# Two transformer blocks on one core: half of x, the large weights and the tap folding move from the setup program into the turning program

## The diff under test

The setup program loads the first four of the eight batches of x, and works out the statistics of the first 16 subtiles (a quarter). The other four batches, value, w1, w2, b2 and the projection weights with their taps are issued by SyncE at the start of the turning program (the last ones were issued by ScalarE before). Quarters two to four of the statistics are worked out in rounds of the turning program, each with its own two powers on GpSimd; the taps are folded by GpSimd in its rounds 12 to 15. Logits and the top 8 are written to their final tensors directly, without the copies from `lg` and `top8`.

```diff
@@ -262,14 +262,13 @@
                     gu_raw=until_experts("gu_raw", [P, 6, DIM]),
                     down_raw=until_experts("down_raw", [P, FFN]),
                 )
-                setup_pass(nc, w, x, key, value, norm_scale, wg, bg, w1, b1, w2, b2,
-                           Wq, Wk, Wv, Wb, conv_q, conv_k, conv_v, rms_w, Wo, w_gate, w_up, w_down)
+                setup_pass(nc, w, x, key, norm_scale, wg, bg, b1, rms_w, Wo, w_gate, w_up, w_down)
                 f.update(
                     xsT=until_experts("xsT", [P, TOKENS]),
                     logits=until_experts("logits", [P, NSUB, EXPERTS]),
                     top=until_experts("top", [P, NSUB, 8]),
                 )
-                turn_pass(nc, w, f)
+                turn_pass(nc, w, f, x, value, w1, w2, b2, Wq, Wk, Wv, Wb, conv_q, conv_k, conv_v)
                 tokens_pass(nc, w, f)
...
-                for b in range(BATCH):
+                for b in range(BATCH // 2):
                     sp.dma_start(acc[:, 8 * b:8 * b + 8, :],
                                  x[b, :, :].rearrange("(j p) d -> p j d", p=P)).then_inc(x_loaded[b], 16)
-                sp.dma_start(w["value"][:, :, :], value.rearrange("(c p) d -> p c d", p=P)).then_inc(w["late"], 16)
-                sp.dma_start(w1_raw[:, :, :], w1.rearrange("e h f -> h e f")).then_inc(w["late"], 16)
-                sp.dma_start(w["w2"][:, :, :], w2.rearrange("e i h -> i e h")).then_inc(w["late"], 16)
-                sp.dma_start(w["b2"][:, :], b2).then_inc(w["late"], 16)
...
-                for i, m in enumerate((Wq, Wk, Wv)):
-                    act.dma_start(qkv_raw[:, i, :], m).then_inc(act_loaded, 16)
-                for i, m in enumerate((conv_q, conv_k, conv_v)):
-                    act.dma_start(taps[:, i, :, :].rearrange("p c t -> p (c t)"),
-                                  broadcast_rows(m.rearrange("c a t -> (c a t)"), P)).then_inc(act_loaded, 16)
-                act.dma_start(wb_raw[:, :], Wb).then_inc(act_loaded, 16)
...
-                pool.wait_ge(act_loaded, conv_loads)
-                for i in range(3):
-                    for t in range(TAPS):
-                        pool.tensor_tensor(w["conv"][:, i, t, :], qkv_raw[:, i, :], taps[:, i, :, t],
-                                           ALU.mult).then_inc(folded, 1)
-                pool.tensor_copy(w["wb"][:, :, :],
-                                 wb_raw[:, :].unsqueeze(2).to_broadcast([P, HEADS, HD])).then_inc(folded, 1)
                 pool.wait_ge(half_set, 1)
             @block.vector
             def _(dve):
-                for b in range(BATCH // 2):
+                for b in range(BATCH // PARTS):
                     dve.wait_ge(x_loaded[b], 16)
                     for j in range(NSUB // BATCH * b, NSUB // BATCH * (b + 1)):
                         dve.bn_stats(st[:, j, :], acc[:, j, :]).then_inc(counted, 1)
-                dve.wait_ge(counted, HALF_SUBS)
+                dve.wait_ge(counted, PART_SUBS)
                 chain = Chain(dve, stats_chain, 0)
-                mean, rs, rr = (w[name][:, 0:HALF_SUBS] for name in ("mean", "rs", "rr"))
-                variance(dve, chain, st[:, 0:HALF_SUBS, :], mean, var[:, :], diff[:, :], tmp[:, :])
+                mean, rs, rr = (w[name][:, 0:PART_SUBS] for name in ("mean", "rs", "rr"))
+                variance(dve, chain, st[:, 0:PART_SUBS, :], mean, var[:, :], diff[:, :], tmp[:, :])
...
+PARTS = 4
+PART_SUBS = NSUB // PARTS
+PART_TILES = TILES // PARTS
...
+            @block.sync
+            def _(sp):
+                for b in range(BATCH // 2, BATCH):
+                    sp.dma_start(acc[:, 8 * b:8 * b + 8, :],
+                                 x[b, :, :].rearrange("(j p) d -> p j d", p=P)).then_inc(w["x_loaded"][b], 16)
+                sp.dma_start(w["value"][:, :, :], value.rearrange("(c p) d -> p c d", p=P)).then_inc(w["late"], 16)
+                sp.dma_start(w["w1_raw"][:, :, :], w1.rearrange("e h f -> h e f")).then_inc(w["late"], 16)
+                sp.dma_start(w["w2"][:, :, :], w2.rearrange("e i h -> i e h")).then_inc(w["late"], 16)
+                sp.dma_start(w["b2"][:, :], b2).then_inc(w["late"], 16)
+                for i, m in enumerate((Wq, Wk, Wv)):
+                    sp.dma_start(qkv_raw[:, i, :], m).then_inc(conv_loaded, 16)
+                for i, m in enumerate((conv_q, conv_k, conv_v)):
+                    sp.dma_start(taps[:, i, :, :].rearrange("p c t -> p (c t)"),
+                                 broadcast_rows(m.rearrange("c a t -> (c a t)"), P)).then_inc(conv_loaded, 16)
+                sp.dma_start(wb_raw[:, :], Wb).then_inc(conv_loaded, 16)
             @block.vector
             def _(dve):
-                def rows_scales(half):
-                    cols = slice(HALF_SUBS * half, HALF_SUBS * half + HALF_SUBS)
+                def rows_scales(part):
...
+                def later_stats(t, u):
+                    st = w["st"]
+                    for part in range(1, PARTS):
+                        begun = PART_TILES * (part - 1)
+                        cols = slice(PART_SUBS * part, PART_SUBS * part + PART_SUBS)
+                        rs = w["rs"][:, cols]
+                        for b in (2 * part, 2 * part + 1):
+                            if t != (0 if part == 1 else begun + b % 2 - 1):
+                                continue
+                            dve.wait_ge(w["x_loaded"][b], 16)
+                            for j in range(NSUB // BATCH * b, NSUB // BATCH * (b + 1)):
+                                dve.bn_stats(st[:, j, :], acc[:, j, :]).then_inc(counted, 1)
+                        if t == begun + 1:
+                            dve.wait_ge(counted, PART_SUBS * part)
+                            variance(dve, chain, st[:, cols, :], w["mean"][:, cols], var[:, :], diff[:, :], tmp[:, :])
+                            dve.tensor_scalar(diff[:, :], var[:, :], EPS, None, ALU.add).then_inc(late_to_root, 1)
+                        if t == begun + 2:
+                            dve.wait_ge(late_rooted, 2 * part - 1)
+                            chain.step(dve.tensor_tensor(tmp[:, :], var[:, :], rs, ALU.mult))
+                            chain.step(dve.tensor_tensor(tmp[:, :], tmp[:, :], rs, ALU.mult))
+                            dve.tensor_scalar(tmp[:, :], tmp[:, :], EPS, None, ALU.add).then_inc(late_to_root, 1)
+                        if t == begun + 3:
+                            dve.wait_ge(late_rooted, 2 * part)
+                            chain.step(dve.tensor_tensor(w["rr"][:, cols], var[:, :], rs, ALU.mult))
+                            rows_scales(part)
...
-                    wait_free(dve, lg_done, t, 1)
+                    logits = f["logits"][:, SUBS * t:SUBS * t + SUBS, :]
                     z = zl[:, :, 0:2 * (DIM + EXPERTS)].rearrange("p a (b k) -> p a b k", b=2)
                     for a in range(2):
                         last = dve.tensor_tensor(zx[u][:, 2 * a:2 * a + 2, :], z[:, a, :, 0:DIM],
                                                  xm[u][:, 2 * a:2 * a + 2, :], ALU.mult)
                         last.then_inc(z_read, 1)
-                        dve.tensor_tensor(lg[u][:, 2 * a:2 * a + 2, :], z[:, a, :, DIM:],
+                        dve.tensor_tensor(logits[:, 2 * a:2 * a + 2, :], z[:, a, :, DIM:],
                                           w["bg"][:, :].unsqueeze(1).to_broadcast([P, 2, EXPERTS]),
                                           ALU.add).then_inc(z_read, 1)
                     dve.wait_ge(z_read, 4 * (t + 1))
                     dve.tensor_reduce(l2[u][:, :], zx[u][:, :, :], AX, ALU.add).then_inc(l2_ready, 1)
                     for j in range(SUBS):
-                        last = dve.max(top[u][:, j, :], lg[u][:, j, :])
-                    chain.step(last)
-                    dve.tensor_copy(f["logits"][:, bass.ds(SUBS * t, SUBS), :], lg[u][:, :, :]).then_inc(lg_done, 1)
-                    chain.step(dve.tensor_copy(f["top"][:, bass.ds(SUBS * t, SUBS), :], top[u][:, :, :]))
+                        dve.max(f["top"][:, SUBS * t + j, :], logits[:, j, :]).then_inc(top_done, 1)
...
-                    half = w["minus_half"][:, 0:1].to_broadcast([P, HALF_SUBS])
-                    if t == 4:
-                        pool.wait_ge(late_to_root, 1)
-                        pool.tensor_tensor(w["rs"][:, HALF_SUBS:], diff[:, :], half, ALU.pow).then_inc(late_rooted, 1)
-                    if t == 5:
-                        pool.wait_ge(late_to_root, 2)
-                        pool.tensor_tensor(var[:, :], tmp[:, :], half, ALU.pow).then_inc(late_rooted, 1)
-                written_out(TILES, [(1, invert), (0, late_root)])
+                    half = w["minus_half"][:, 0:1].to_broadcast([P, PART_SUBS])
+                    for part in range(1, PARTS):
+                        begun = PART_TILES * (part - 1)
+                        cols = slice(PART_SUBS * part, PART_SUBS * part + PART_SUBS)
+                        if t == begun + 1:
```

(68 more changed lines are left out.)

## What the kernel has to compute

```python
x = inputs                                     # (8, 1024, 128)
xn = layernorm(x)
# attention over 512 fixed key and value rows
w = xn @ key.T
w = w / sqrt(sum(w*w, -1)) * sqrt(512)
a = gelu(w) @ value
# 16 experts, top 4 by logits; xn is scaled by its mean square first
xr = xn * rsqrt(mean(xn*xn) + 1e-5) * norm_scale
gates = softmax over the top 4 of (xr @ wg + bg)
e = xn + sum_e gates[e] * (clipped_glu(xr @ w1[e] + b1[e]) @ w2[e] + b2[e])
x = x + a + e
# second block: projections with a 4-tap causal convolution per channel,
# a chunked delta rule, and a feed-forward part with fp4 rounding
xn = layernorm(x)
x = x + delta(silu(conv4(xn @ Wq)), ..., sigmoid(xn @ Wb)) @ Wo + fp4_ffn(xn)
```

## Where the time went without the edit

| what | before |
|---|---|
| median of 3 runs | 1572.5 us (1570.75 to 1573.77) |
| span of the profiled execution (no other time of it is given) | 1571.9 us |
| mean granted TensorE clock | 0.937 |
| busy: TensorE, VectorE, ScalarE, GpSimd | 84%, 83%, 56%, 11% |
| setup program | to about 31 us |
| turning program | about 31 to 137 us |
| TensorE busy, 31 to 64 us | 20.85 of 33 us, clock 0.80 |
| TensorE busy, 100 to 142 us | 37.09 of 42 us, clock 1.00 |

### Its profile

One profiled execution on the slowest core, in us unless ns is written; L12 is line 12 of the kernel. 1 busy time (PEld: TensorE's weight loads), 2 busy tenths in 40 slices (PEclk: granted clock), 3 DMA queues, 4 the chain that ended last, 5 costly groups with the idle time before them and its releaser, 6 DMA issues. The chain is left out here.

```text
span 1571.9 us, 37812 instructions
## 1 busy us (share of the span) xinstructions
PE 1317.8 (84%) x13575; PEld 993.8 (63%) x13575; DVE 1307.0 (83%) x2878; ACT 887.1 (56%) x1651; POOL 174.0 (11%) x110
## 2 busy tenths in 40 slices
PE   2689979999999999999969999327777776788887
PEld 1566756777777777777757777225444444566666
DVE  4776539999999999999968898378788883899996
ACT  1575338877777777777747777202122111667664
POOL 2410000100000000000022222200000000211221
PEclk9899989999999999999979999659799999899998
DMA  8000013344344433344413554622222001011110
GB/s 242 1 1 1 7 35 105 119 127 119 119 115 122 122 121 118 123 118 122 120 28 109 158 154 137 234 93 84 84 84 84 31 30 64 27 61 60 60 60 21
DMA packets 122266, 142.31 MB, mean 91 GB/s; under 512 B 8768, under 2 KB 78752, under 8 KB 121120
## 3 DMA queue, kind: packets, MB, share of 16 engines
q1 hardware_dynamic: 117712, 134.52, 28.2%
q10 hardware_dynamic: 4432, 6.08, 1.1%
HBM read 106.49 MB, written 34.08 MB: 89 GB/s over the span
## 5 line engine op out<-in xcount | busy, mean ns | idle before, releaser
L1215 ACT ACTIVATE glu_a<-moe_a,b1s 128x512 f32<-128x512 f32 x256 | 176.1, 688 | 121.0 <-DVE a_lo L1292 67.1
L1268 DVE TENSOR_TENSOR glu_a<-glu_a,gate_row 128x512 f32<-128x512 f32 x256 | 174.6, 682 | 0.0
L1113 PE MATMUL moe_a<-x_hi,w_hi 128*128 128x512 f32 x256 | 129.5, 506 | 5.2 <-DVE w_lo L1277 5.2
L1292 DVE TENSOR_TENSOR a_lo<-glu_a,a_hi 128x512 fp32r<-128x512 f32 x192 | 130.8, 682 | 1.4 <-PE moe_y L1143 1.4
L1191 ACT ACTIVATE a_hi<-glu_a 128x512 fp32r<-128x512 f32 x192 | 120.5, 627 | 2.2 <-DVE glu_a L1268 2.0
L1114 PE MATMUL moe_a<-x_lo,w_hi 128*128 128x512 f32 x256 | 100.8, 394 | 0.0
L1115 PE MATMUL moe_a<-x_hi,w_lo 128*128 128x512 f32 x256 | 100.7, 393 | 0.0
L1115 PE MATMUL moe_b<-x_hi,w_lo 128*128 128x512 f32 x256 | 100.5, 392 | 0.0
L1114 PE MATMUL moe_b<-x_lo,w_hi 128*128 128x512 f32 x256 | 100.4, 392 | 0.0
L1260 DVE SCALAR_TENSOR_TENSOR glu_a<-glu_a,keyT 128x512 f32<-128x512 f32 x128 | 100.2, 783 | 0.1
L1113 PE MATMUL moe_b<-x_hi,w_hi 128*128 128x512 f32 x256 | 100.3, 392 | 0.0
(11 more groups left out here) (284 smaller groups left out, 3329.6 us busy)
## 6 DMA issues: line engine op xcount, KB each, us to landing
gate_row<-gate_scratch SPq DMA_DIRECT2D x256, 256.0 KB, 3.2
kq_in<-kq_scratch SPq DMA_DIRECT2D x8, 1024.0 KB, 7.6
acc<-in_L_attn_inputs SPq DMA_DIRECT2D x8, 512.0 KB, 10.6
kq_scratch<-q_out SPq DMA_DIRECT2D x16, 256.0 KB, 2.9
xq_scratch<-qT SPq DMA_DIRECT2D x16, 256.0 KB, 2.0
v_scratch<-v_out SPq DMA_DIRECT2D x16, 256.0 KB, 2.3
k_scratch<-k_out SPq DMA_DIRECT2D x16, 256.0 KB, 2.8
k_rows_scratch<-k_rows SPq DMA_DIRECT2D x16, 256.0 KB, 3.2
```

The lines of the kernel that those rows point to most:

```text
L1113: pe.matmul(bank[:, :], w1_hi[:, e, s, :], hi, start=True, stop=False)
L1215: act.activation(glu_a[e % 4][:, :], ps_a[u][:, :], ACT.Gelu_apprx_sigmoid, bias=w["b1"][:, 0, e:e + 1]).then_inc(a_glu, 1)
L1268: dve.tensor_tensor(a, a, gate_row[e % 4][:, :], ALU.mult).then_inc(weighted, 1)
L1292: dve.tensor_tensor(a_lo[i % 2][:, :], glu_a[e % 4][:, :], a_hi[i % 3][:, :], ALU.subtract)\
```

## On the chip

The edit saved 1.0% of the run time.

| what | before | after |
|---|---|---|
| median | 1572.0 us (1570.75 to 1573.77, 4 runs) | 1559.7 us (1554.37 to 1560.32, 4 runs) |
| profiled execution's own time | not given | 1559.36 us |
| its span | 1571.9 us | 1557.4 us |
| mean granted TensorE clock | 0.937 | 0.930 |
| turning starts | 31.32 us | 15.02 us |

The ratio of the times is 0.9899, with a 95% interval of 0.9875 to 0.9922: 12 to 20 us faster, and 12.3 us by the medians. The change gained 16.3 us ahead of the turning program and 1.3 us in it, and delta starts 18.0 us earlier. The span is only 14.5 us shorter, because the last two programs, delta and finish, took 3.5 us longer in this execution.

A forecast was written before the change was run, and what follows sets the result against it. The prediction took SyncE's issuing of the last load, b2, to set the end of setup while VectorE idled. Turning 15.3 us earlier, with rounds at +0 us, gave 1572.5 - 15.3 = 1557 us, range 1551.5 to 1562.

The forecast's parts named there:

- Start of turning: End of the setup program: with SyncE no longer ending last, turning starts near 16 us, 15.3 us earlier.
- Rounds: Turning rounds: added statistics, variance and roots (8.4 us) cancel against shorter GpSimd powers (4.6 us) and hidden waits: +0 us.
- Copies of logits and top 8: Turning rounds: the two copies taken out lie beside GpSimd's inversion and bring nothing.
- The moved loads: Turning program: loads take 26 us from fifth x issue to b2 landing near 42 us, before first scoring near 47 us.
- the way to a slower kernel: Early turning rounds: moved loads come too late and stall by more than 15.3 us, ending near 1576 us; slower 0.03.
- Later programs just shift: Programs after turning: they only start earlier, with no gain or loss of their own forecast.

## Looking back

### Why the prediction was right, and where its terms were off

The forecast was 1557 us, 15.3 us less than before, with all of it from an earlier start of the turning program and nothing from its rounds, in each of which one tile of x is centred, transposed and scaled. Measured was a median of 1559.7 us, a ratio of 0.9899 (0.9875 to 0.9922), 12.3 us less by the medians. On another chip the same change gained 19.4 us by the medians (0.9874, 0.9825 to 0.9923), so 15.3 us is within what was measured both times. The mechanism was right. That the total came so near is in part luck: in the profiles the programs up to delta gained 18.0 us, 2.7 us more than forecast, and the last two lost 3.5 us, where nothing was forecast.

**Main cause.** The setup program used to end when SyncE had issued its last load, b2, at 30.87 us, with VectorE idle for 7.44 us. Issuing half of x and the large weights one program later took that end away, and the turning program starts at 15.02 us instead of 31.32 us, 16.3 us earlier. It is the condition for everything else. With all loads issued in setup again, and the rest of the change kept, turning started at 31.47 us and the time could not be told from that of the kernel before (ratio 0.9993, 0.9978 to 1.0008), while VectorE idled for 13.32 us.

**The gain needs all three parts, in an order.** They are the moved loads, statistics of a quarter of x in setup instead of a half, and the folding of the taps (with its seven loads) moved out of setup. Each part moves the end of setup to the next engine in line:

| kernel | what ends setup | turning starts |
|---|---|---|
| before | SyncE issuing b2 | 31.32 us |
| loads moved alone | VectorE, half statistics behind the fourth block of x | 24.80 us |
| and quarter statistics | GpSimd folding taps, at 20.34 us; VectorE ends at 19.20 us | 20.69 us |
| and folding moved (the change) | VectorE, quarter statistics and copies | 15.02 us |

(The start of one and the same kernel differed by 0.5 to 0.8 us between two profiles.) So the loads alone gave 6.5 us of the 16.3, the quarter statistics 4.1 us more, and the folding 5.7 us more; without the loads the other two moved the start not at all. The 5.7 us belong to the seven loads on ScalarE, which kept VectorE waiting 3.60 us for its first root, and to the folding together.

**The terms of the forecast.**

- Start of turning. Forecast 16 us, measured 15.02 us. The four x issues were put at half the time of eight, 8.3 us; they took 4.98 us, which lay off the path. From the variance to the last copy 6 us were forecast and 4.8 us measured (9.61 to 14.41 us). I had cut too little for the folding beside it: with the folding put back into setup, the same stretch took 9.4 us, of which 3.3 us was a longer wait for ScalarE, so an estimate of 6.1 us without that. The boundary, 0.5 us, measured 0.60 us.
- Rounds. Forecast plus or minus nothing, measured 1.3 us less. From the first centring to the ninth they took 49.29 us (49.20 us before), from there to the sixteenth 42.03 us (42.72 us), and the rest is the end of the program. The added 16 statistics and two more sequences of variance and roots, 8.4 us by the forecast, were to be paid for by the shorter powers on GpSimd (4.6 us) and by waits on TensorE (about half of 8.4 us). Both held: from the sum of the squared norm to the scaling the 16 rounds took 34.8 us in all and now take 29.6 us, most of the drop in the two rounds that had held a long power (4.67 and 3.64 us, now 1.81 us each), and VectorE's waits for TensorE ahead of the product of the squared norm fell from 13.6 to 9.3 us.
- Copies of logits and top 8. That taking them out brings nothing was nearly right: in a usual round it takes 1.81 us from the start of the norm's sum to the scaling (103.59 to 105.40 us), and took 1.86 us.
- The moved loads. They were feared as the way to a slower kernel, and they stall nothing in the changed kernel. They were to land near 42 us, since from the issue of the fifth block of x to the landing of b2 the kernel before was read to take 26 us. Its trace has 29.6 us there; in the changed kernel it was 21.0 us, and b2 landed at 36.0 us, 9.7 us after its issue. The misreading changed nothing, with the first scoring at 46 us. The timeline of the kernel after shows SyncE's issue of b2, the statistics of the fifth block of x in round 3, and the first scoring; neither of the two readers waits for a load:

```profile
26.31 5.72 SPq L530 DMA_DIRECT2D b2s<-in_L_ffn_b  x1
...
35.68 1.64 DVE L562 BATCH_NORM_STATS2 st<-acc 128x6 f32<-128x128 f32 x8
...
46.11 3.62 PE L738 MATMUL first_w<-xsT,keyT 128*128 128x512 f32 x4
```

With the loads moved alone, however, a wait of 3.42 us for the fifth block of x stood in round 0: there the first round needs a block that has only just been issued. The quarter split avoids it, since the second quarter of x is loaded in setup.

- "Later programs just shift". This is the term that the profiles bear out least. Up to the start of delta the kernel is 18.0 us ahead (1001.15 to 983.17 us), more than forecast; delta and finish give 3.5 us back. Two profiles of the kernel before already differ by 2.8 us there, 568.12 and 570.95 us from the start of delta to the last instruction. In four profiles of kernels with moved loads it was 571.3 to 574.2 us, and with all loads in setup 568.0, 568.1 and 571.0 us. That this part varies by itself is shown. But each of the four with moved loads is longer than each of the three without, so the change may also add a microsecond or two to it. Three of those four ran on one chip and two of the three on another, so the runs do not tell the change from the chip, and this is left open.

### What to carry to other kernels

A program boundary waits for the slowest engine, and the issuing of loads counts as work: look at what ends last ahead of each boundary, and move issues that nobody needs yet into the next program. When one engine's end is taken away, read off the next one before counting the gain; here the loads alone gave 6.5 us of 16.3, and the other parts alone nothing. Look at who reads a moved load first: a block of x read in the very round in which it was issued cost a wait of 3.42 us, and one issued three rounds ahead cost none.

### What the runs showed of the hardware

**VectorE and GpSimd slow each other, by kind of instruction.** When the folding was put back into setup, a 128x16 product of two tensors that ran beside it took 0.49 us, and the reciprocal ahead of it 0.25 us. In the kernel after, with GpSimd idle, the timeline has for the same two:

```profile
11.56 0.25 DVE L378 RECIPROCAL rs<-diff 128x16 f32<-128x16 f32 x1 [0.28 <-ACT diff L340]
11.85 0.18 DVE L379 TENSOR_TENSOR stat_tmp<-var,rs 128x16 f32<-128x16 f32 x1
```

The product takes 0.18 us, and the reciprocal is the same. A tensor with a scalar takes 0.17 us there and 0.44 us beside the folding; eight 128x128 statistics take 1.64 us in either case. The Trainium skill, "SBUF — State Buffer", section "Who interferes with whom", states that over a pair of ports that the two engines share, a VectorE instruction with two SBUF inputs contends with GpSimd's reads, and one in a two-port mode, which copies and tensor-scalar ones can enter, contends with GpSimd too, while an instruction with at most one SBUF input outside those modes does not. This case's traces agree, with the numbers above; in which mode an instruction ran they do not show. It also shows in the changed kernel's rounds that fold (timeline of the kernel after), where GpSimd's three products meet the centring and the scaling (1.58 us instead of 1.10 us, 1.00 us instead of 0.69 us):

```profile
93.46 1.92 POOL L657 TENSOR_TENSOR convs<-qkv_raw,taps 128x128 f32<-128x128 f32 x3
94.13 1.58 DVE L583 TENSOR_SCALAR xm<-acc,mean,rr 128x128 f32<-128x128 f32 x4
...
98.76 1.00 DVE L608 SCALAR_TENSOR_TENSOR xs<-xm,inv 128x512 f32<-128x512 f32 x1 [0.81 <-POOL inv L631]
```

GpSimd pays as well: in each of these rounds the second of its three products takes 0.96 to 0.98 us, and the other two 0.51 to 0.52 us. The rounds hide nearly all of it: from the thirteenth to the sixteenth centring it took 18.23 us with the folding (88.28 to 106.51 us), and 17.84 us with the folding in setup.

**One round depends on the clock.** The first round that scores lasted 7.55, 8.00 and 9.02 us in three kernels with the same work in it, at a mean granted clock of 1.00, 0.93 and 0.81 (1.00 is the level of 2.4 GHz). In the third TensorE had stood waiting for ScalarE for 2.45 us in the middle of its scores (ScalarE loaded a table then, 1.28 us), and the four matmul instructions behind that wait took 3.46 us, where they took 1.98 us in the other two. The four ahead of the wait had taken 1.88 us there, and 3.42 and 3.62 us in the other two, which then waited 0.76 and 0.34 us. So the fast ones came too early for ScalarE and gained nothing, and the slow ones behind the wait counted in full. The third kernel, the one with the folding in setup:

```profile
50.95 1.88 PE L734 MATMUL first_w<-xsT,keyT 128*128 128x512 f32 x4
...
53.35 1.28 ACT L693 ACT_TABLE_LOAD   x1
...
55.29 3.46 PE L734 MATMUL first_w<-xsT,keyT 128*128 128x512 f32 x4 [2.45 <-ACT first_gel L693]
```

The difference of 1 us between rounds is more than the folding costs or saves in all of them.

**The issue of the small load b2 (8 KB) took SyncE 5.70 to 5.72 us** in all seven profiles, and it follows the 1 MB load of w2, whose issue takes 3.55 to 3.57 us. It hardly varies with what else is moving, so it looks like a fixed cost of the loads ahead of it rather than a wait for a busy memory; that is an inference. No run changed the order or shape of these loads, so the cause stays open. The issue of x is different: four batches took 4.98 us in the kernel after and eight took 16.61 us before, so the later ones cost more each (0.44 us the first, 1.8 to 3.7 us each of the last four).
